# Halved layer normalisations, TensorE running counts and ScalarE token scaling in a two-layer attention and expert kernel

**Profiler page.** How to read it: one execution, slowest core, us unless ns; L and a number is a source line. 1 busy time by engine, 2 the same in 40 slices (tenths; PEclk the granted TensorE clock), 3 DMA queues, 4 the chain that set the end, 5 groups by cost and what they waited for, 6 DMA issues and landing times.

```text
span 1753.8 us, 27846 instructions
## 1 busy us (share of the span) xinstructions
PE 1694.1 (97%) x9963; PEld 722.2 (41%) x9963; DVE 1293.5 (74%) x1859; ACT 1124.7 (64%) x2255; POOL 115.5 (7%) x345
## 2 busy tenths in 40 slices
PE   6799999999999999999999999999999999999797
PEld 4522222222222222222222222322477757777686
DVE  7788888888888888888888888776266666666733
ACT  5377777777777777777777777677743365555332
POOL 0000001000010000000000000000000000000055
PEclk9899999999999999999999999999999999999999
DMA  3231120211202112021120211000211500000443
GB/s 112 33 46 22 18 30 14 32 22 18 31 12 34 16 15 26 4 28 16 16 26 5 27 16 16 4 3 1 88 28 38 146 28 1 1 1 23 123 115 103
DMA packets 57628, 58.80 MB, mean 34 GB/s; under 512 B 14121, under 2 KB 52473, under 8 KB 55881
## 3 DMA queue, kind: packets, MB, share of 16 engines
q1 hardware_dynamic: 53587, 50.97, 15.4%
q0 software_dynamic: 2752, 5.67, 1.0%
q10 hardware_dynamic: 1152, 0.39, 0.1%
HBM read 31.17 MB, written 6.26 MB: 21 GB/s over the span
## 4 chain that ended last, share of the span: by engine, by line
PE 88%; DVE 5%; ACT 3%; issue 2%; DMA 2%; SPq 0%; POOL 0%; POOLq 0%; ACTq 0%; DVEq 0%
PE ps L738 23%; PE ps L731 22%; PE ps L652 19%; PE ps L910 5%; PE ps L891 5%; PE ps L848 3%; PE ps L820 3%; PE ps L899 2%; PE ps L1048 1%; DMA k_parts<-xs_sorted 1%; ACT probs L1174 1%; DVE step_max L1382 1%; PE ps L668 1%; PE ps L760 0%; DMA kbufs<-in_ctx_dram 0%
## 5 line engine op out<-in xcount | busy, mean ns | idle before, releaser
L1382 DVE TENSOR_REDUCE step_max<-ps 128x2 f32<-128x1024 f32 (+1 forms) x832 | 963.3, 1200 | 210.4 <-PE ps L652 210.3
L1174 ACT ACTIVATE probs<-ps 128x512 f32<-128x512 f32 x1632 | 842.2, 606 | 282.1 <-PE ps L731 281.9
L731 PE MATMUL ps<-qbufs,kbufs 78*128 78x512 bf16 x1632 | 499.0, 382 | 3.3 <-ACT probs L1174 1.4
L652 PE MATMUL ps<-kbufs,qbufs 75*128 75x512 bf16 (+1 forms) x1664 | 491.9, 377 | 8.0 <-DVE step_max L1382 4.6
L738 PE MATMUL ps<-probs,v 128*9 128x512 f32 x3264 | 435.3, 595 | 0.0
L731 PEld LDWEIGHTS ps<-qbufs,kbufs 78*128 78x128 bf16 x1632 | 124.0, 96 | 533.0 <-ACT probs L1174 425.7
L652 PEld LDWEIGHTS ps<-kbufs,qbufs 75*128 75x128 bf16 x1664 | 162.0, 98 | 162.3 <-DVE step_max L1382 8.0
L1590 DVE COPY probs<-ps 128x512 f32<-128x512 f32 (+1 forms) x104 | 69.8, 671 | 86.2 <-PE ps L899 86.1
L738 PEld LDWEIGHTS ps<-probs,v 128*9 128x9 f32 x3264 | 49.6, 89 | 168.1 <-ACT probs L1174 143.6
L1231 ACT COPY k_parts<-ps 128x512 f32<-128x512 f32 (+1 forms) x104 | 59.1, 569 | 85.0 <-PE ps L891 84.7
L910 PE MATMUL ps<-kbufs,probs 128*128 128x128 f32 (+1 forms) x816 | 109.0, 277 | 0.1
(11 more groups left out here) (270 smaller groups left out, 904.7 us busy)
## 6 DMA issues: line engine op xcount, KB each, us to landing
kbufs<-k_parts SPq DMA_DIRECT2D x45, 306.0 KB
kbufs<-in_L_ffn_We_dram SPq DMA_DIRECT2D x62, 64.0 KB, 1.9
xs_sorted<-zeros POOLq DMA_DIRECT2D x39, 64.5 KB, 1.9
k_parts<-xs_sorted SPq DMA_DIRECT2D x9, 258.0 KB
kbufs<-in_ctx_dram SPq DMA_DIRECT2D x2, 1152.0 KB
qbufs<-q_parts SPq DMA_DIRECT2D x96, 24.0 KB
kbufs<-in_ctx_dram SPq DMA_DIRECT2D x2, 1024.0 KB, 9.3
v<-L_ffn_routed_gate_w_dram SPq DMA_DIRECT2D x16, 128.0 KB, 2.6
```

The costliest lines, as they stand in the source:

```text
L652: last = pe.matmul(ps[:, 3 + t, 0:w], qbuf[n % 3][0:ROW_SHIFT, t * P:(t + 1) * P], kbuf[h % 3][0:ROW_SHIFT, s * BANK:s * BANK + w], start= ...
L731: pe.matmul(ps[:, bank_of(place), :], kbuf[(n // 2) % 3][0:ROWS, t * P:(t + 1) * P], qbuf[n % 3][0:ROWS, :], start=True, stop=True).then_i ...
L1174: act.activation(probs[:, u % SLOTS, :], ps[:, bank_of(place), :], ACT.Exp, scale=SCALE)\
L1382: dve.tensor_reduce(step_max[:, n % 2, 2 * pair:2 * pair + 2, s], ps[:, 3 + 2 * pair:5 + 2 * pair, 0:w], AX.X, ALU.max)\
```

**Starting point.**

| what | value |
|---|---|
| median of three runs | 1756.68 us (1756.4 to 1756.95) |
| profiled execution | 1755.83 us, span 1753.8 us |
| PE busy | 1694.1 us, 97% of the span |
| DVE busy | 1293.5 us, 74% |
| ACT busy | 1124.7 us, 64% |
| POOL busy | 115.5 us, 7% |
| chain that ended last | PE 88%, DVE 5%, ACT 3%, issue 2%, DMA 2% |
| mean granted clock of TensorE | 0.988 of full speed |

**Task.**

```python
x = x + L0_xattn(layernorm(x), ctx, ctx, mask, ...)
x = x + L0_ffn(layernorm(x), ...)      # shared + sum over 31 experts of gate * expert + x
x = x + L1_xattn(layernorm(x), ctx, w_sim, b_sim, W_qv, b_qv)
x = x + L1_ffn(layernorm(x), ...)

# L1_xattn: Sim = hc @ w1 + (hq @ w2)^T + (hc * w3) @ hq^T + b; A = softmax(Sim); features @ W_qv
# L1_ffn, routing:
logits = x @ gate_w
topk_ids = argmax(logits); scores = sigmoid(max(logits))
xs = x * scores
order = argsort(topk_ids)              # tokens sorted by expert, then grouped matmuls
```

**Patch.** There are three parts.

- The second and third normalisations (after the attention and after the experts of layer 0) run in halves of four tiles: sums, variances and the spread of the first half are taken before the second half's residual is added, and the turns on TensorE and copies on ScalarE go by halves. Before the co-attention VectorE writes `ew` for the first tile itself, from the first half; the column products of `rc_ready` come after the first tile's similarities. The two `keep_warm(…, 27)` become 20 and 22.
- The count of tokens for each expert in all earlier tiles is accumulated by TensorE in PSUM, by matmuls with all ones over broadcast gates, and the rank in the tile by the same accumulation. The loop of eight dependent additions on VectorE and the addition of the counts to the ranks are gone.
- The tokens are multiplied by their scores by eight ScalarE activations, where one VectorE operation did it.

```diff
@@ TensorE: output projection, second normalisation @@
+            def turn_rows(bank, first):
+                for t in range(TT):
+                    if t % 4 == 0:
+                        pe.wait_ge(S["xn_ready"], first + t // 4)
+                    last = pe.transpose(ps[:, bank + t // 4, (t % 4) * P:(t % 4 + 1) * P], xn[:, t, :], ident[:, :])
+                    if t % 4 == 3:
+                        last.then_inc(S["turn_ready"], 1)
...
-            last.then_inc(S["attn_ready"], 1)
-            keep_warm(7, 27)
-            pe.wait_ge(S["xn_ready"], 2)
-            turn(pe, xn, 0)
+                if t % 4 == 3:
+                    last.then_inc(S["attn_ready"], 1)
+            keep_warm(7, 20)
+            turn_rows(0, 2)
@@ TensorE: third normalisation, co-attention @@
-            keep_warm(4, 27)
-            pe.wait_ge(S["xn_ready"], 3)
-            turn(pe, xn, 6)
-            for t in range(TT):
-                wait_turned(pe, 4, t)
-                last = pe.matmul(ps[:, 5, 2 * t:2 * t + 1], xnT[:, t * P:(t + 1) * P], cols[:, 2:3], start=True, stop=True)
-            last.then_inc(S["rc_ready"], 1)
+            keep_warm(4, 22)
+            turn_rows(6, 4)
...
             pe.wait_ge(S["ew_staged"], 1)
             for c in range(STEPS):
                 similar(0, c)
+            wait_turned(pe, 4, 0)
+            wait_turned(pe, 4, 4)
+            for t in range(TT):
+                last = pe.matmul(ps[:, 5, 2 * t:2 * t + 1], xnT[:, t * P:(t + 1) * P], cols[:, 2:3], start=True, stop=True)
+            last.then_inc(S["rc_ready"], 1)
@@ TensorE: routing @@
+            def ranks(half):
+                pe.wait_ge(S["gates1_ready"], half + 1)
+
+                def block(a, b):
+                    return ps[:, 6, a * experts1:b * experts1]
+
+                if half == 0:
+                    pe.matmul(block(0, 1), tri[:, :], gates[:, 0, :], start=True, stop=True, skip_group_check=True)
+                for t in range(4 * half, 4 * half + 4):
+                    src = gates[:, t:t + 1, :].to_broadcast([P, TT - t, experts1])
+                    last = pe.matmul(block(t + 1, TT + 1), ones[:, :], src, start=(t == 0), stop=(t == TT - 1), skip_group_check=True)
+                a = max(4 * half, 1)
+                last = pe.matmul(block(a, 4 * half + 4), tri[:, :], gates[:, a:4 * half + 4, :].rearrange("p t e -> p (t e)"),
+                                 start=False, stop=True, skip_group_check=True)
+                if half:
+                    last.then_inc(S["rank_ready"], 1)
...
-            pe.wait_ge(S["gates1_ready"], 2)
-            pe.matmul(ps[:, 7, 0:TT * experts1], ones[:, :], gates[:, :, :].rearrange("p t e -> p (t e)"), start=True, stop=True)\
-              .then_inc(S["rank_ready"], 1)
-            pe.matmul(ps[:, 6, 0:TT * experts1], tri[:, :], gates[:, :, :].rearrange("p t e -> p (t e)"), start=True, stop=True)\
-              .then_inc(S["rank_ready"], 1)
+            ranks(0)
+            ranks(1)
@@ ScalarE @@
-            deviations()
+            deviations(0, 4)
+            deviations(4, TT)
...
+            act.wait_ge(S["score1_ready"], 1)
+            act.wait_ge(S["xn_ready"], 7)
+            for t in range(TT):
+                last = act.activation(xs_out[:, t, 0:DIM], xn[:, t, :], ACT.Identity, scale=small[:, 48 + t:49 + t])
+            last.then_inc(S["xs_ready"], 1)
@@ VectorE: normalisations @@
+            def normalise_halves(src):
+                spread_of(src, 4, TT)
+                variances(4, TT)
+                deviate(src, 0, 4, 0, 4)
+                deviate(src, 4, TT, 4, TT)
...
-            dve.wait_ge(S["attn_ready"], 1)
             dve.wait_ge(S["res_ready"], 1)
-            link(dve.tensor_tensor(x_nat[:, :, :], banks2(2), res[:, :, :], ALU.add))
+            for half in range(2):
+                cut = slice(4 * half, 4 * half + 4)
+                dve.wait_ge(S["attn_ready"], 1 + half)
+                link(dve.tensor_tensor(x_nat[:, cut, :], ps[:, 2 + half, :].rearrange("p (t n) -> p t n", n=DIM), res[:, cut, :], ALU.add))
+                if half == 0:
+                    spread_of(x_nat, 0, 4)
+                    variances(0, 4)
             dve.sem_inc(S["y_read"], 10)
-            layernorm(x_nat)
+            normalise_halves(x_nat)
...
+                        if n == 2 * items0 - 2:
+                            dve.wait_ge(S["y_read"], n + 11)
+                            spread_of(res, 0, 4)
+                            variances(0, 4)
...
-            layernorm(res)
+            normalise_halves(res)
+            dve.wait_ge(S["turn_copied"], 7)
+            dve.tensor_scalar(ew[:, :], xnT[:, 0:P], cols[:, 4:5], cols[:, 3:4], ALU.mult, ALU.add).then_inc(S["ew_staged"], 1)
+            dve.wait_ge(S["turn_copied"], 8)
+            dve.tensor_scalar(turned[:, P:], xnT[:, P:], cols[:, 4:5], cols[:, 3:4], ALU.mult, ALU.add)\
+               .then_inc(S["ew_ready"], 1)
             link(dve.tensor_tensor(x_nat[:, :, :], res[:, :, :],
                                    bqv_row[:, :].rearrange("p (a n) -> p a n", a=1).to_broadcast([P, TT, DIM]), ALU.add))
-            dve.wait_ge(S["turn_copied"], 8)
-            dve.tensor_scalar(turned[:, :], xnT[:, :], cols[:, 4:5], cols[:, 3:4], ALU.mult, ALU.add)\
-               .then_inc(S["ew_ready"], 1)
@@ VectorE: routing @@
-            dve.wait_ge(S["score1_ready"], 1)
-            dve.tensor_tensor(xs_out[:, :, 0:DIM], xn[:, :, :],
-                              small[:, 48:56].rearrange("p (t a) -> p t a", a=1).to_broadcast([P, TT, DIM]), ALU.mult)\
-               .then_inc(S["xs_ready"], 1)
...
             dve.wait_ge(S["rank_ready"], 1)
-            totals = ps[:, 7, 0:TT * E1].rearrange("p (t e) -> p t e", e=E1)
-            for t in range(TT):
-                link(dve.tensor_tensor(count[:, t + 1, :], totals[:, t, :], count[:, t, :], ALU.add))
-            link(dve.tensor_tensor(fills_f, count[:, TT, :].rearrange("p (e a) -> p e a", a=1).to_broadcast([P, E1, extra1]),
+            link(dve.tensor_tensor(fills_f, ps[:, 6, TT * E1:(TT + 1) * E1].rearrange("p (e a) -> p e a", a=1).to_broadcast([P, E1, extra1]),
...
-            dve.wait_ge(S["rank_ready"], 2)
-            link(dve.tensor_tensor(place_f, ps[:, 6, 0:TT * E1].rearrange("p (t e) -> p t e", e=E1), count[:, 0:TT, :], ALU.add))
-            link(dve.tensor_tensor(place_f, place_f, gates[:, :, :], ALU.mult))
+            link(dve.tensor_tensor(place_f, ps[:, 6, 0:TT * E1].rearrange("p (t e) -> p t e", e=E1), gates[:, :, :], ALU.mult))
```

More of the change, by code:

```diff
@@ L263, in build_program @@
         counted = (TT + 1) * experts1
-        count = route1[:, 0:counted].rearrange("p (t e) -> p t e", e=experts1)
         pad = experts1 // 2
@@ L567, in stage_ew @@
                 pool.tensor_copy(ew[:, :], turned[:, bass.ds(q * P, P)]).then_inc(S["ew_staged"], 1)
-            for q in range(TT):
+            for q in range(1, TT):
                 stage_ew(q)
@@ L982, in _ @@
                     keep_warm(5, 2 + t)
-                    pe.wait_ge(S["xn_ready"], 4 + t // 4)
+                    pe.wait_ge(S["xn_ready"], 6 + t // 4)
                 last = pe.transpose(ps[:, 6 + t // 4, (t % 4) * P:(t % 4 + 1) * P], xn[:, t, :], ident[:, :])
@@ L1427, in _, with spread_of, variances, deviate @@
                 normalise(half)
+            def spread_of(src, a, b):
+                for t in range(a, b):
+                    last = dve.bn_stats(stats[:, t, :], src[:, t, :])
+                link(last)
+            def variances(a, b):
+                norms[0] += 1
+                for t in range(a, b):
+                    last = dve.bn_aggr(mean_var[:, t, :], stats[:, t, :])
+                link(last)
+                dve.tensor_scalar(rstd[:, 1, a:b], mean_var[:, a:b, 1:2].rearrange("p t a -> p (t a)"), EPS, None, ALU.add)\
+                   .then_inc(S["var_ready"], 1)
+            normed = [1]
+            def deviate(src, a, b, lo, hi):
+                normed[0] += 1
+                dve.wait_ge(S["std_ready"], normed[0])
+                link(dve.reciprocal(rstd[:, 1, a:b], rstd[:, 0, a:b]))
+                for t in range(lo, hi):
+                    last = dve.tensor_scalar(xn[:, t, :], src[:, t, :], mean_var[:, t, 0:1], rstd[:, 1, t:t + 1],
+                                             ALU.subtract, ALU.mult)
+                last.then_inc(S["xn_ready"], 1)
+                dve.wait_ge(S["xn_ready"], normed[0])
+            def normalise_halves(src):
[3 more added lines that the diff above has]
+                deviate(src, 4, TT, 4, TT)
             def banks2(b):
                 return ps[:, b:b + 2, :].rearrange("p b (t n) -> p (b t) n", n=DIM)
-            dve.wait_ge(S["attn_ready"], 1)
             dve.wait_ge(S["res_ready"], 1)
-            link(dve.tensor_tensor(x_nat[:, :, :], banks2(2), res[:, :, :], ALU.add))
+            for half in range(2):
[5 more added lines that the diff above has]
+                    variances(0, 4)
```

(8 more changed lines are left out.)

**Forecast.** TensorE bounds the whole kernel, but VectorE's chain of waits bounds the three changed stages; terms sum to 5.8 us, plus 0.9 us mean clock share, less something for unseen waits: 1750.3 us, range 1748.3 to 1752.8 us.

**After the run.** The edit hardly moved the run time (-0.42%).

| what | before | changed |
|---|---|---|
| median | 1756.68 us (1753.38 to 1759.15, 7 runs) | 1749.68 us (1748.52 to 1752.29, 7 runs) |
| ratio to before | | 0.9958, 95% interval 0.9947 to 0.9970 |
| span of the profiled execution | 1753.8 us | 1746.8 us |
| mean granted clock | 0.988 | 0.991 |

The account below looks back on a forecast made before the run.

Parts of the forecast that it names:

- the second normalisation, counted as a gain of 1.2 us: After the attention: working in halves gains a net 1.2 us, from an earlier start and shorter end less repeated work.
- the routing, counted at 2.6 us: From gates to slots: VectorE loses operations worth 3.5 us with gaps; 2.6 us remain after waiting for TensorE.
- the third normalisation, counted at 2.9 us: Behind layer 0's experts: net 2.0 us, plus 0.9 us as the mean of the clock's share.
- 2.0 us sooner: Co-attention similarities: a 3.3 us delay, 1.95 us of it column products, shrinks to 0.7 to 0.9 us of turns.
- even odds: First eight similarity pieces: about 1.9 us lost to a halved clock, which may not fall without the narrow products.
- 1.0 us at the start: Second normalisation: the first half's addition starts after half of the 2.07 us projection, 1.0 us earlier.
- 0.7 us at the end: Second normalisation: logits began 1.4 us behind the last normalised tile; with the first half turned, put at 0.7 us.
- 0.5 us of work done twice: Second normalisation: a second reciprocal, variance addition and their waits give back about 0.5 us.
- the way to lose: Both early stages: gaps between half turns lower the clock, 1.9 us each; with token loads no earlier, 1757.3 us.
- three operations of VectorE: Routing: VectorE loses operations of 1.22, 1.77 and 0.42 us, with gaps 3.5 us.
- 0.9 us of waiting for TensorE's counts: Routing: TensorE's accumulation of the counts ends about 0.9 us after VectorE would want it.
- the scatter and the token loads: Behind the routing: slots, scatter, token loads and the shared expert's second half all move by the routing's 2.6 us.

**Why the prediction was right, and where its reasons were not.**

**The time.** The forecast was 1750.3 us, and 1749.68 us were measured. The main cause is the third normalisation, the one behind the experts of layer 0. In the changed kernel TensorE goes from the turned tiles straight into the co-attention's similarities, at full clock, where it ran eight narrow one-column products, waited for weights staged through GpSimd, and then ran at half clock. From the last expert output to the first turned probabilities that stage took 22.88 us in place of 26.34 us, 3.5 us less: 2.0 us by the earlier start, 1.5 us behind it (14.13 us in place of 15.60 us). In the other four profiled kernels that kept this part it took 22.86 or 22.87 us. With the products alone put back ahead of the similarities it took 28.45 us, and the kernel 1752.68 us, 3.0 us more than changed by the medians. The routing gave 2.2 us more.

That the forecast came within 0.6 us is in part luck. In the profiled execution the second normalisation, counted as a gain of 1.2 us, lost 0.9 us; the routing, counted at 2.6 us, gave 2.2 us; the third normalisation, counted at 2.9 us, gave 3.5 us; and 2.1 us lie in code that the change leaves alone.

**The start of the similarities.** The prediction expected them 2.0 us sooner, and they came 2.0 us sooner (8.75 us behind the last expert output in place of 10.74 us). Behind the last normalised tile they start after 0.9 us in place of 3.3 us, and VectorE's part ahead of it grew by 0.4 us, both as expected. The reason given was incomplete. It said that 1.95 us of the old delay were the column products. In truth two things ended together there: the products, and the path through VectorE's scaling of all eight tiles and GpSimd's copy, whose end at 1401.62 us lay 0.1 us ahead of the first similarity. With the products alone moved away in the kernel before, the similarities still started 10.56 us behind, and the kernel took 1755.09 us, no measurable difference. The changed kernel also turns the tiles in halves and has VectorE write the first weights itself, from the first half; with these the move pays. No run takes the halves and VectorE's weights apart, so which of them it needs isn't shown.

**The clock there.** The prediction gave even odds to the 1.9 us lost at half clock, as if it hung on the products. The profiles tie it to more than the products. The clock fell with the products ahead (the kernel before, and the changed kernel with them put back), and it fell with the products away but a wait of 2.0 us in their place. It stayed at 1.00 in all five profiles of kernels with products away and no such wait. There is one profile of each form in which it fell, so how surely it falls isn't shown. The 26 pieces of the similarities took 11.48 us in each of the five; in the timeline of the kernel before it was 13.10 us, so the clock gave back 1.6 us.

**The second normalisation.** The prediction expected 1.2 us from working in halves: 1.0 us at the start, 0.7 us at the end, less 0.5 us of work done twice. The measured terms were 0.8, 0.8 and 0.5 us, so the structure gave 1.1 us up to the logits. At full clock the stage, from the projection to the first bias matmul of the experts, takes 29.32 us against 30.60 us before, 1.3 us less. But in the profile of the changed kernel it took 31.48 us, since TensorE's clock fell to half between 1270 and 1272 us and came back after 1276 us. The prediction had named just this, at 1.9 us, as the way to lose; it cost 2.2 us (31.48 - 29.32). Of the four profiles with this stage as in the changed kernel, the clock fell in two and stayed up in two. So the step that failed is to count the full 1.2 us: the gain is 1.3 us in one execution and a loss of 0.9 us in another. With the second normalisation whole again the kernel took 1748.95 us, no measurable difference from 1749.68 us.

The Trainium skill's page "TensorE: Matmul & The Clock Gate", under "What's actually happening", shows two states of the clock, full and half, and says that the same kernel starts cold for a different number of matmuls from run to run. The stretches agree with the two states (1.00 and 0.50, with values between only where a change lies inside a stretch). The page's spread is that of a kernel's start; here a spread of the same kind shows in mid-kernel, with the clock fallen in two of four profiles of a stage whose code is the same.

What makes the fall at the second normalisation is not settled. With 0.69 us of identity matmuls in the gap between the two half turns the clock stayed up in the one profile taken, and the kernel took 1747.34 us; but it stayed up in two profiles without them as well.

**The routing.** The prediction took off three operations of VectorE, 3.5 us with their gaps, and gave back 0.9 us of waiting for TensorE's counts, 2.6 us in all. The wait was 1.08 us, and 2.2 us remained (9.54 us to 7.31 us from gates to slots), so the three operations were worth 3.3 us. The terms can't be credited one by one, either. With the scaling alone put back on VectorE, its 1.22 us filled the wait, and gates to slots took 7.27 us: the move to ScalarE gained nothing while the counts come from TensorE. With the counts alone put back it took 8.54 us, so the counts are worth 1.23 us with the scaling away, and 2.27 us with the scaling on VectorE.

**What followed.** The prediction said that the scatter and the token loads would move with the slots. They did: the load of the first token tiles was issued 12.46 us behind the slots before and 12.43 us after, and the first token tile was turned 15.47 us and 15.50 us behind them. Before, TensorE's own warming matmuls ran up to that tile; in the changed kernel it had been done with them and waited 0.96 us for the load.

**What stays open.** The stages that the change touches sum to 4.8 us in the profiles (3.5 + 2.2 - 0.9), and to 7.0 us where the clock stays up at the second normalisation. The profiled executions differ by 7.0 us; 1.3 us of it lie ahead of the change, in the attention, and 0.8 us behind it, in the expert tiles. The profiled kernels started the projection anywhere from 1260.70 to 1262.45 us, with the code ahead of it unchanged, so I read the 1.3 us as variation and not as gain. No run tells how much of the 0.8 us is.

**What to carry to other kernels.**

Where two things end together ahead of a stage, taking one away gains nothing: here the column products and the staged weights had both to go, and with the products alone moved the kernel took 1755.09 us against 1756.68 us, within its noise. An engine's wait makes room for another engine's or its own work, so terms on both sides of a wait must not be added; here 1.22 us of scaling were worth 0.0 us beside a wait of 1.08 us. A stage of TensorE made of short turns, gaps and narrow products should be costed at full and at half clock, and looked at in more than one profile before its gain is believed; here it took 29.3 or 31.5 us with the same code.

**What the runs showed of the hardware that was not expected.**

The clock fell without a long wait: at the second normalisation the longest wait of TensorE ahead of the fall was 0.71 us, and it cost 2.2 us. The same instructions with the same waits kept it at 1.00 in two other profiles. At the third normalisation it fell in the kernel before with 0.40 us as the longest wait, ahead of products of one column in place of full work. It fell with 0.77 us as the longest wait where the products were put back into the changed kernel, and with a wait of 2.0 us and no products where they alone were moved away in the kernel before. How often it falls in each of these forms, one profile of each can't tell.
